# Staging query and key operands for attention: a column order that lets six transfers of 32 partitions replace twelve of 16

## The chip, the core and the metric

The kernel runs on one NeuronCore of a Trainium2 chip. Its engines are TensorE (PE), VectorE (DVE), ScalarE (ACT), GpSimd (POOL) and SyncE (SP, which here only issues DMA transfers). Sixteen DMA engines move data between HBM and SBUF. The metric is device microseconds of one execution; lower is better.

## What is computed

One transformer block with adaptive layer norm, in float32, for 4 sequences of 1024 tokens and a width of 512. The attention has 16 heads of 32 coordinates with rotary position coding (RoPE) on queries and keys, and the MLP has an inner width of 2048.

```python
mod = (_silu(L0_c) @ L0_wmod).reshape(L0_c.shape[0], 6, 1, -1)
...
h = _layernorm(x, axis=-1) * (1 + ca) + sa
x = x + ga * _L0_attn_ref(h, L0_attn_Wq, L0_attn_Wk, L0_attn_Wv, L0_attn_Wo)
h = _layernorm(x, axis=-1) * (1 + cb) + sb
x = x + gb * _L0_ffn_ref(h, L0_ffn_w_gate_up, L0_ffn_w_down)
...
q = _rope(split_heads(x @ Wq.T))
k = _rope(split_heads(x @ Wk.T))
scores = jnp.einsum('bhqd,bhkd->bhqk', q, k) / math.sqrt(dk)
scores = jnp.where(causal[None, None], scores, -jnp.inf)
attn = jax.nn.softmax(scores, axis=-1)
```

The order in which the host lays out the columns of Wq and Wk is free, as long as queries and keys share it: a score sums over the 32 coordinates of a head.

## The kernel before

The program has four stages, each a block of instruction streams that ends with a barrier: `project` (layer norm, q, k, v and RoPE), `attend`, `merge` (output projection and second layer norm) and `mlp`.

**The two parts of a number.** Each float32 operand of a product is held as a high and a low part, and a product is the sum hi*hi + hi*lo + lo*hi. For scores the three terms stand one above the other along the contraction: the query operand of a group of four heads holds the rows hi, hi, lo, and the key operand the rows hi, lo, hi. With 32 coordinates each, that is 96 partitions of 4 heads x 1024 tokens. Two more partitions of the query operand (rows 96 and 97) take the negated row maxima of the scores, so that the product comes out with the maximum already taken off.

**From project to attend through HBM.** `project` works on 8 tiles of 512 tokens. For each it makes q and k in four pieces (n = 0 and 1 are q, 2 and 3 are k), splits each into parts on ACT (`r_split`, line 493) and POOL, and stores them with `store_r` (line 303, two transfers of 512 KB) to HBM scratch tensors `q_hi`, `q_lo`, `k_hi` and `k_lo`, with one row of 1024 tokens for each coordinate of each head. ACT does not fill a buffer again until the store from it two pieces ago has landed. `stage_terms` (lines 162 to 169) brings the rows of one batch b and one group g of four heads back into SBUF. For each operand and term it issues two transfers, one for each half `a` of the coordinates: the even ones of the rotary pairs and the odd ones. Each moves 16 coordinates x 4 heads x 1024 tokens, 256 KB, to 16 partitions. Twelve such transfers, 3 MB, stage a group.

**Who stages when.** All of these transfers go through SP's one queue. `project` stages group (0, 0) before its last two tiles (line 316; the last tile's PE stream waits for it at line 619) and (0, 1) late in its last tile (line 288). `attend` starts with the value loads `attend_vs` and the staging of (0, 2) and (0, 3). It then goes through the groups (b, g) in order. A group's stream on SP is: the store of the previous group's second half of the context (`ctx`, line 837), `RowMaxima.store` for the following group (line 158, the two rows of maxima, called m rows below), then, when the group's last product has read its operands (`pv_done`), the staging of (b + 1, g) into the same buffers, its `attend_vs`, and the store of this group's first half of the context. So the m rows of the following group are issued after the staging which the previous group started.

**What PE does in a group.** While it multiplies out group (b, g) (line 891: logits, lines 907 and 923: values and sums), it also computes the scores of the following group for their row maxima (line 116), which DVE reduces. The first logits of the following group (line 891, step s = 0) wait until its m rows have landed (`m_stored`), and they stand in the PE stream ahead of the group's last values.

The host function `paired` orders the columns of Wq and Wk. Before, the row of `q_hi` counts as (batch, half of the groups, a, group within the half, head i, pair f): for one coordinate, the four heads of a group lie 16 rows apart. The RoPE tables `cos` and `sin` have 128 partitions and follow the same order.

Of the kernel before, what the change touches and what calls it, by code (L numbers as in the profile page):

```python
# [24 lines left out]
P = 128  # L25
B, S, D = 4, 1024, 512
H = 16
DK = D // H
HALF = DK // 2
# [6 lines left out]
HG = 4  # L36
# [5 lines left out]
DMA = 16  # L42
# [4 lines left out]
def raw(ap):  # L47

    return ap.bitcast(F32)
# [112 lines left out]
def stage_terms(sp, b, g, q, k, q_d, k_d, staged):  # L162

    for dst, src, order in ((q, q_d, (0, 0, 1)), (k, k_d, (0, 1, 0))):
        for term, part in enumerate(order):
            rows = src[part].rearrange("(b g a h i f) s -> b g h a f i s", b=B, g=2, a=2, h=2, i=HG)
            for a in range(2):
                at = term * DK + a * HALF
                sp.dma_start(raw(dst[at:at + HALF]), rows[b, g // 2, g % 2, a]).then_inc(staged, DMA)


def project(nc, top, x, wqkv, cT, wmod, cos, sin, ident_d, mask_d, q_d, k_d, v_d, gates, modc):
# [12 lines left out]
    with ExitStack() as ctx:  # L185
        def sb(name, shape, dt=F32):
            return ctx.enter_context(nc.sbuf_tensor(f"project_{name}", shape, dt))

        def sem(name):
            return ctx.enter_context(nc.semaphore(f"project_{name}"))  # L190


        w = [[sb(f"w{m}{part}", [P, KT, D], F32R) for part in "hl"] for m in "qkv"]
# [11 lines left out]
        g, sign, mag = mod_rows[:, 0:2], slots[1][:, 0:2, 0:P], slots[3][:, 0:2, 0:P]  # L205
# [7 lines left out]
        h = [[sb(f"h{u}{part}", [P, KT, TILE], F32R) for part in "hl"] for u in range(2)]  # L213
# [12 lines left out]
        ident_in, mask_loaded, staged, ones_set = sem("ident_in"), sem("mask_loaded"), sem("staged"), sem("ones_set")  # L226
# [28 lines left out]
        def _(sp):  # L255
# [24 lines left out]
            def tile(i, u, last):  # L280
                t = i * 2 + u
                if not last:
                    sp.wait_ge(xn_done, (t + 1) * SUB)
                    sp.dma_start(xt[u][:], x_t[t + 2]).then_inc(x_in[u], DMA)
                for n in range(4):
                    if last and u == 1 and n == 3:
                        sp.wait_ge(pair_done, NT * 4)
                        stage_terms(sp, 0, 1, top.second_q, top.second_k, q_d, k_d, top.second_staged)
                    store_r(i, u, n)
                to = v_d.rearrange("(b g u s p) c -> b u g p s c", b=B, g=2, u=2, s=SUB)  # L290
                for s in range(0, SUB, 2):
                    sp.wait_ge(v_out_done, t * SUB + s + 2 + CR_V)
                    for half in range(2):
                        sp.dma_start(to[i, u, half, :, s:s + 2], v_out[:, s:s + 2, half * D // 2:(half + 1) * D // 2]
                                     ).then_inc(v_stored, DMA)
# [18 lines left out]
            for i in range(2):  # L314
                sp.wait_ge(r_stored[i], 2 * DMA * (2 * 2 + 1))
            stage_terms(sp, 0, 0, top.q, top.k, q_d, k_d, staged)
            for u in range(2):
                tile(NT // 2 - 1, u, True)
# [233 lines left out]
        def _(pe):  # L552
# [11 lines left out]
            def rotary_pair(i, u, n, between=None):  # L564
                t = i * 2 + u
                pe.wait_ge(prod_done, t * 4 + n + 1)
                for a in range(2):
                    cols = (n % 2 * 2 + a) * P
                    for step in range(3 * KT):
                        (ws, hs), k = PASSES[step // KT], step % KT  # L570
                        last = nc.tensor.matmul(pair[n % 2][:, a], w[n // 2][ws][:, k, cols:cols + P], h[u][hs][:, k],
                                                start=(step == 0), stop=(step == 3 * KT - 1))
                        if a == 1 and step == 3 * KT - 1:
                            last.then_inc(pair_done, 1)
                        if between and k == KT - 1:
                            between()

            def value(i, u, s, between=None):
                t = i * 2 + u
                pe.wait_ge(v_out_done, t * SUB + s + 1)  # L580
                for step in range(3 * KT):
                    (hs, ws), k = PASSES[step // KT], step % KT
                    last = nc.tensor.matmul(v_ps[:, s % 2], h[u][hs][:, k, s * P:(s + 1) * P], w[2][ws][:, k],
                                            start=(step == 0), stop=(step == 3 * KT - 1))
                    if step == 3 * KT - 1:
                        last.then_inc(v_done, 1)
                    if between and k == KT - 1:
                        between()
# [17 lines left out]
            def last_tile(i, u):  # L606

                units = iter(range(len(top.UNITS)))

                def unit():  # L610
                    top.products(pe, 0, 0, next(units), turned, top.q, top.k)

                def two_units():
                    for n in [n for _, n in zip(range(2), units)]:
                        top.products(pe, 0, 0, n, turned, top.q, top.k)

                pe.wait_ge(h_lo_done, ((i * 2 + u) + 1) * KT + CR_HLO)
                pe.wait_ge(hf_done, NT * KT + CR_HF)
                pe.wait_ge(staged, 12 * DMA)
                pe.wait_ge(top.const_done, 2)  # L620
                for n in range(4):
                    rotary_pair(i, u, n, unit)
                for s in range(SUB - 1):
                    value(i, u, s, two_units)
                pe.wait_ge(ones_set, HG)
                top.turn(pe, 0, 0, turned)
                value(i, u, SUB - 1)
# [30 lines left out]
            for part in PARTS[1]:  # L658
                modulation(part)
            tile(NT // 2 - 1, 0, True)  # L660
            last_tile(NT // 2 - 1, 1)


# [35 lines left out]
def attend(nc, top, to_come, x, woT, gates, q_d, k_d, v_d, ctx_d):  # L699
# [62 lines left out]
    with ExitStack() as ctx:  # L762
# [6 lines left out]
        def sem(name):  # L769
            return ctx.enter_context(nc.semaphore(f"attend_{name}"))  # L770
# [24 lines left out]
        staged = [top.second_staged if g == 1 else sem(f"staged{g}") for g in range(NG)]  # L795
# [7 lines left out]
        c_stored = [sem(f"c_stored{c}") for c in range(CH)]  # L803

        CR_EXP, CR_PV, CR_OUT, CR_CN, CR_REC = RING, BUFS, 2, CH, 1
        STAGE = 12 * DMA

        def before(b, g):

# [15 lines left out]
        def _(sp):  # L825
# [4 lines left out]
            def stage(b, g):  # L830
                stage_terms(sp, b, g, qs[g], ks[g], q_d, k_d, staged[g])
                stage_v(b, g)
# [47 lines left out]
        def _(pe):  # L880
# [47 lines left out]
            def group(b, g, first, last):  # L928
                following = (b, g + 1) if g + 1 < NG else (b + 1, 0)
                final = last and g == NG - 1  # L930
                for s in range(NS):

                    for at, part in enumerate(ORDER):
# [10 lines left out]
                        if not final:  # L944
                            for n in SLOTS[s * PARTS + at]:
                                if n == 0:
                                    pe.wait_ge(staged[following[1]], (following[0] + (following[1] > 0)) * STAGE)
                                top.products(pe, *following, n, score, qs[following[1]], ks[following[1]])
# [967 lines left out]
def block_program(nc, x, wqT, wkT, wvT, woT, w_guT, w_downT, cT, wmod, cos, sin, ident, mask, out):  # L1916
    def scratch(name, shape):
        return nc.dram_tensor(name, shape, F32).ap()

    q_d = [scratch(f"q_{part}", [B * D, S]) for part in ("hi", "lo")]  # L1920
    k_d = [scratch(f"k_{part}", [B * D, S]) for part in ("hi", "lo")]
    v_d = scratch("v", [B * 2 * S, D // 2])
    ctx_d = scratch("ctx", [B * D, S])
    h_d = scratch("h", [NT * P, KT * TILE])
    x1_d = scratch("x1", [T, D])
    gates = scratch("gates", [B, 2, D])
    with nc.sbuf_tensor("modc", [P, 4, B, KT], F32) as modc, ExitStack() as feed_ctx:
        with nc.sbuf_tensor("mlp_third", [P, 2, TILE], F32) as third, nc.sbuf_tensor("mlp_hidden", [P, NJ, 2, TILE], F32) as hidden:
            pass
        with nc.psum_tensor("mlp_banks", [P, 8, TILE], F32) as banks:  # L1930
            pass
        with ExitStack() as ctx:
            top = RowMaxima(nc, ctx)
            project(nc, top, x, (wqT, wkT, wvT), cT, wmod, cos, sin, ident, mask, q_d, k_d, v_d, gates, modc)
            to_come = ForMerge(nc, ctx, top)
            attend(nc, top, to_come, x, woT, gates, q_d, k_d, v_d, ctx_d)
            feed = Feed(nc, feed_ctx, h_d, w_guT, third, hidden)
            merge(nc, top, to_come, banks, feed, x, ctx_d, x1_d, h_d, modc)
        mlp(nc, banks, feed, w_downT, gates, x1_d, out)
# [32 lines left out]
```

## Time and profile before

| | us |
|---|---|
| median of 3 runs | 2157.87 (2153.86 to 2160.99) |
| the profiled execution | 2158.4 |
| its span, first to last instruction | 2156.7 |
| PE busy | 2017.2 |
| POOL busy | 1055.9 |
| DVE busy | 1238.2 |
| ACT busy | 948.4 |

`project` takes the first 354 us, `attend` the time until about 975 us, and `merge` ends near 1160 us; the rest is `mlp`. All times "at" a point are from the start of the span. In the rows, SPq and ACTq are the streams that issue transfers; "out<-in" names destination and source. A DMA view counts packets by size: a packet is one contiguous run, and a packet of 4 bytes is the count that an engine adds to a semaphore when its share of a transfer is done. The KB of a transfer are of both kinds of memory alike, and its landing is the time from its issue to its last count.

### The profile page before, as it was taken

To read this page: it belongs to the slowest core of one execution; us is meant where nothing else is said; L and a number is where in the kernel's file an instruction comes from. 1 tells how busy PE (TensorE), PEld (TensorE's weight loads), DVE (VectorE), ACT (ScalarE), POOL (GpSimd) and SP (SyncE) were. 2 spreads that over 40 slices of the span, in tenths; PEclk is the share of its full clock that TensorE was granted. 3 is DMA by queue.
4 is the path that set the end of the run, shared out by engine and by line. 5 is a ranking of instruction groups with operands and counts; after the bars stand their busy time and mean duration, and the time that the engine had idled before them with its cause. 6 is when DMAs were issued, how large, how long until landed. Compare 5 with 4: busy or idle time off the path is not lost. (4 is left out here: it accounts for less than half of the span.)

```text
span 2156.7 us, 31852 instructions
## 1 busy us (share of the span) xinstructions
PE 2017.2 (94%) x10676; PEld 1475.5 (68%) x10676; DVE 1238.2 (57%) x1906; ACT 948.4 (44%) x1770; POOL 1055.9 (49%) x769
## 2 busy tenths in 40 slices
PE   6999986799999999999977999989999999989998
PEld 4888864355555555554866878868887788868786
DVE  6675754577776777774553555445555455455522
ACT  2222212355565555564654554344443454434532
POOL 4565541343343343445683456544465455654434
PEclk8999997899999999999998999999999999999999
DMA  7545649876886787512952212322132211422113
GB/s 278 196 172 195 147 163 168 125 104 102 114 122 95 107 117 97 111 51 86 348 197 74 72 48 75 108 73 74 50 105 87 79 50 55 131 69 67 46 40 108
DMA packets 178887, 242.80 MB, mean 113 GB/s; under 512 B 10256, under 2 KB 101680, under 8 KB 177712
## 3 DMA queue, kind: packets, MB, share of 16 engines
q1 hardware_dynamic: 172304, 231.37, 44.9%
q10 hardware_dynamic: 6432, 9.47, 1.3%
q8 instruction: 88, 1.44, 0.3%
q14 instruction: 63, 0.52, 0.1%
HBM read 164.77 MB, written 75.51 MB: 111 GB/s over the span
## 5 line engine op out<-in xcount | busy, mean ns | idle before, releaser
L1048 ACT ACTIVATE attend_probs<-attend_trans 128x512 f32<-128x512 f32 (+3 forms) x768 | 335.8, 492 | 281.9 <-PE attend_trans L891 278.9
L131 DVE TENSOR_REDUCE top_maxima<-attend_score 128x1 f32<-128x384 f32 (+3 forms) x330 | 196.6, 633 | 106.5 <-PE attend_score L122 106.2
L1090 POOL TENSOR_SCALAR_AFFINE_SELECT attend_probs<-attend_probs 128x512 f32<-128x512 f32 x128 | 81.5, 637 | 292.9 <-ACT attend_probs L1048 292.9
L131 DVE TENSOR_REDUCE top_first<-attend_score 128x1 f32<-128x512 f32 x240 | 155.4, 685 | 34.4 <-PE attend_score L116 33.9
L1595 PE MATMUL mlp_banks<-feed_rows_h,feed_w1h 128*128 128x512 f32 x448 | 142.4, 400 | 26.0 <-ACT mlp_hidden L1604 22.8
L907 PE MATMUL attend_acc<-attend_probs,attend_vs 128*32 128x512 f32 (+3 forms) x1536 | 164.3, 500 | 1.1 <-POOL attend_probs L1090 0.7
L1595 PE MATMUL mlp_banks<-feed_rows_h,feed_w0h 128*128 128x512 f32 x448 | 141.8, 398 | 14.0 <-ACT mlp_hidden L1604 13.1
L1500 POOL TENSOR_TENSOR feed_w1l<-mlp_sums,feed_w1h 128x768 fp32r<-128x768 f32 (+1 forms) x62 | 80.1, 1292 | 128.8 <-ACT feed_w1h L1494 128.8
L1500 POOL TENSOR_TENSOR feed_w0l<-mlp_sums,feed_w0h 128x768 fp32r<-128x768 f32 (+1 forms) x62 | 80.0, 1291 | 127.3 <-ACT feed_w0h L1494 127.3
L1595 PE MATMUL mlp_banks<-feed_rows_h,feed_w1l 128*128 128x512 f32 x448 | 140.9, 396 | 0.0
L1595 PE MATMUL mlp_banks<-feed_rows_l,feed_w1h 128*128 128x512 f32 x448 | 140.6, 396 | 0.0
L1595 PE MATMUL mlp_banks<-feed_rows_l,feed_w0h 128*128 128x512 f32 x448 | 139.9, 394 | 0.0
L1595 PE MATMUL mlp_banks<-feed_rows_h,feed_w0l 128*128 128x512 f32 x448 | 139.7, 393 | 0.0
L1748 ACT ACTIVATE mlp_hidden<-mlp_hidden 128x512 f32<-128x512 f32 x64 | 40.5, 634 | 221.2 <-DVE mlp_hidden L1820 221.2
L1824 DVE TENSOR_TENSOR mlp_third<-mlp_banks,mlp_third 128x512 f32<-128x512 f32 x64 | 44.3, 692 | 159.1 <-ACT mlp_third L1604 159.1
L1111 POOL TENSOR_TENSOR top_v_out<-attend_probs 128x2048 f32<-128x2048 f32 x16 | 73.5, 4595 | 95.0 <-ACT attend_probs L1048 95.0
L1595 PEld LDWEIGHTS mlp_banks<-feed_rows_h,feed_w1h 128*128 128x128 f32 x448 | 85.5, 193 | 46.7 <-issue 29.4
L1595 PEld LDWEIGHTS mlp_banks<-feed_rows_h,feed_w0h 128*128 128x128 f32 x448 | 85.5, 193 | 35.2 <-issue 17.6
L451 POOL TENSOR_TENSOR project_r_lo<-project_r,project_r_hi 128x1024 fp32r<-128x1024 f32 x32 | 76.9, 2402 | 51.3 <-ACT project_r_hi L493 51.3
L1723 PE MATMUL mlp_banks<-mlp_wd1h,mlp_hid1h 128*128 128x512 f32 x256 | 99.8, 390 | 0.0
L1723 PE MATMUL mlp_banks<-mlp_wd1h,mlp_hid1l 128*128 128x512 f32 x256 | 99.6, 389 | 0.0
L1723 PE MATMUL mlp_banks<-mlp_wd1l,mlp_hid1h 128*128 128x512 f32 x256 | 99.6, 389 | 0.0
(227 smaller groups left out, 5024.7 us busy)
## 6 DMA issues: line engine op xcount, KB each, us to landing
feed_raw<-w_guT SPq DMA_DIRECT2D x62, 512.0 KB, 4.5
mlp_wd_raw<-w_downT SPq DMA_DIRECT2D x64, 256.0 KB, 2.8
project_xt<-x SPq DMA_DIRECT2D x8, 1024.0 KB, 6.0
q_hi<-project_r_hi SPq DMA_DIRECT2D x16, 512.0 KB, 2.8
q_lo<-project_r_lo SPq DMA_DIRECT2D x16, 512.0 KB, 3.7
k_hi<-project_r_hi SPq DMA_DIRECT2D x16, 512.0 KB, 2.8
k_lo<-project_r_lo SPq DMA_DIRECT2D x16, 512.0 KB, 3.7
v<-top_v_out SPq DMA_DIRECT2D x32, 256.0 KB, 3.8
```

The costliest lines, as they stand in the source:

```text
L131: self.nc.vector.reduce_max(to, scored, AX.X).then_inc(self.unit_read, 1)
L451: nc.gpsimd.tensor_tensor(r_lo[n % 2][:], r[n % 2][:], raw(r_hi[n % 2][:]), ALU.subtract).then_inc(r_lo_done, 1)
L907: last = nc.tensor.matmul(acc[i * DK:(i + 1) * DK, 0, off:], vs[g][:, j, i * DK:(i + 1) * DK], probs[s % BUFS][:, i, off:], start=j == 0, ...
L1048: nc.scalar.activation(probs[s % BUFS][:, i, off:], trans[:, (s * HG + i) % RING, off:], ACT.Exp, scale=SCALE).then_inc(exp_done, 1)
L1090: nc.gpsimd.affine_select(block_, block_, [[0, HG], [1, P]], ALU.is_ge, 0.0, base=0, channel_multiplier=-1).then_inc(masked, 1)
L1111: nc.gpsimd.tensor_tensor(total[:], so_far[:], probs[s % BUFS][:], ALU.add).then_inc(added, 1)
L1500: self.nc.gpsimd.tensor_tensor(lo, source, raw(hi), ALU.subtract).then_inc(self.w_lo_done, 1)
L1595: last = self.nc.tensor.matmul(banks[:, j % 2 * 3 + bank], self.w[j % 2][ws][:, w_at, k], self.rows[hs][:, rows_at, k], start=which in (1, ...
L1723: last = nc.tensor.matmul(banks[:, s], hid_s[j % 2][hs][:, s // SUB, s % SUB * P:(s % SUB + 1) * P], wd[j % 2][ws][:], start=j == 0 and on ...
L1748: nc.scalar.activation(hidden[:, j, 0], hidden[:, j, 0], ACT.Silu).then_inc(silu1_done, 1)
L1824: nc.vector.tensor_tensor(third[:, j % 2], banks[:, j % 2 * 3 + 2], third[:, j % 2], ALU.add).then_inc(up2, 1)
```

## The change

The host orders the columns as (half of the groups, a, group within the half, pair f, head i), so that for one coordinate the four heads of a group lie in adjacent rows of HBM: 4 x 1024 floats, 16 KB, in one run. `stage_terms` then takes a whole term, both halves `a`, in one transfer to 32 partitions: six transfers of 512 KB instead of twelve of 256 KB. The rows of half a = 0 and of half a = 1 lie 512 KB apart in HBM, with the other group of the pair between them, so the source pattern of such a transfer is 2 x 16 runs of 16 KB; the destination pattern is 32 partitions of 16 KB. Before, both patterns were 16 x 4 runs of 4 KB. The two counts that wait for a staging fall from 12 to 6 transfers. The RoPE tables are permuted on the host and keep their size. No other instruction changes.

```diff
     for dst, src, order in ((q, q_d, (0, 0, 1)), (k, k_d, (0, 1, 0))):
         for term, part in enumerate(order):
-            rows = src[part].rearrange("(b g a h i f) s -> b g h a f i s", b=B, g=2, a=2, h=2, i=HG)
-            for a in range(2):
-                at = term * DK + a * HALF
-                sp.dma_start(raw(dst[at:at + HALF]), rows[b, g // 2, g % 2, a]).then_inc(staged, DMA)
+            rows = src[part].rearrange("(b g a h f i) s -> b g h a f (i s)", b=B, g=2, a=2, h=2, i=HG)
+            sp.dma_start(raw(dst[term * DK:(term + 1) * DK]).rearrange("p i s -> p (i s)"), rows[b, g // 2, g % 2]
+                         ).then_inc(staged, DMA)
...
-                pe.wait_ge(staged, 12 * DMA)
+                pe.wait_ge(staged, 6 * DMA)
...
-        STAGE = 12 * DMA
+        STAGE = 6 * DMA
...
-        return np.asarray(w).reshape(2, H // 2, HALF, 2, D).transpose(4, 0, 3, 1, 2).reshape(D, D)
+        return np.asarray(w).reshape(2, 2, HG, HALF, 2, D).transpose(5, 0, 4, 1, 3, 2).reshape(D, D)
...
-    angle = np.arange(S, dtype=np.float32)[:, None] * inv[None, :]
+    angle = np.arange(S, dtype=np.float32)[:, None] * inv[None, :].repeat(HG, axis=1)
...
-        "cos": np.tile(np.cos(angle).T, (P // HALF, 1)), "sin": np.tile(np.sin(angle).T, (P // HALF, 1)),
+        "cos": np.tile(np.cos(angle).T, (2, 1)), "sin": np.tile(np.sin(angle).T, (2, 1)),
```

On SP in the loop of `attend`, from the m rows of one group to those of the next, the stream was as follows. A row is the line, the destination and the source, and the steps of the destination; `second_q`, `top_q` and `top_k` are operand buffers of groups, `top_hi` and `top_lo` hold the m rows.

```order
L158 DMA second_q<-top_hi 1x32x128
L158 DMA second_q<-top_lo 1x32x128
L169 DMA top_q<-q_hi 16x4x1024 x4
L169 DMA top_q<-q_lo 16x4x1024 x2
L169 DMA top_k<-k_hi 16x4x1024 x2
L169 DMA top_k<-k_lo 16x4x1024 x2
L169 DMA top_k<-k_hi 16x4x1024 x2
L828 DMA attend_vs<-v 128x8x128
L837 DMA ctx<-attend_cn 128x512 x2
L158 DMA third_q<-top_hi 1x32x128
L158 DMA third_q<-top_lo 1x32x128
```

In the same place it now is:

```order
L158 DMA second_q<-top_hi 1x32x128
L158 DMA second_q<-top_lo 1x32x128
L167 DMA top_q<-q_hi 32x1x4096 x2
L167 DMA top_q<-q_lo 32x1x4096
L167 DMA top_k<-k_hi 32x1x4096
L167 DMA top_k<-k_lo 32x1x4096
L167 DMA top_k<-k_hi 32x1x4096
L827 DMA attend_vs<-v 128x8x128
L836 DMA ctx<-attend_cn 128x512 x2
L158 DMA third_q<-top_hi 1x32x128
L158 DMA third_q<-top_lo 1x32x128
```

Nothing changes its place: the m rows of `third_q` follow the staging of `top_q` and `top_k`, `attend_vs` and two context stores, as before. Only the staging itself has half as many transfers of another shape.

## Rows read from the trace of the kernel before

**Rows 1.** The page: busy time by engine, and the main DMA queue.

```profile
PE 2017.2 (94%) x10676; PEld 1475.5 (68%) x10676; DVE 1238.2 (57%) x1906; ACT 948.4 (44%) x1770; POOL 1055.9 (49%) x769
...
q1 hardware_dynamic: 172304, 231.37, 44.9%
```

**Rows 2.** Busy time by stretch (us from the span's start), columns in the first line.

```profile
core 0: us, PE busy (x) PEld busy (x) DVE busy (x) ACT busy (x) POOL busy (x), PEclk, DMA share, GB/s
...
354.00:416.00 62.00, 46.58 (x283) 25.00 (x283) 32.19 (x51) 24.13 (x54) 16.17 (x12) 0.80 0.93 152
416.00:855.00 439.00, 433.56 (x3080) 234.15 (x3072) 327.27 (x543) 251.28 (x573) 184.50 (x132) 1.00 0.77 107
```

**Rows 3.** DMA view, transfers: count, KB of one, median us to landing.

```profile
gates<-project_mod_rows SPq DMA_DIRECT2D x4, 4.0 KB
second_q<-top_hi SPq DMA_DIRECT2D x4, 16.0 KB, 2.1
```

**Rows 4.** DMA view, packets: 246.7 to 249.2 us, then 609.8 to 612.5 us.

```profile
DMA packets 48, 0.02 MB, mean 7 GB/s; under 512 B 16, under 2 KB 48, under 8 KB 48
...
DMA packets 96, 0.03 MB, mean 12 GB/s; under 512 B 32, under 2 KB 96, under 8 KB 96
```

**Rows 5.** DMA view: 1124.7 to 1127.3 us (two lines), 275 to 279, 2051 to 2054.

```profile
DMA packets 128, 1.05 MB, mean 403 GB/s; under 512 B 0, under 2 KB 0, under 8 KB 0
...
q1 hardware_dynamic: 128, 1.05, 97.4%
...
DMA packets 836, 1.61 MB, mean 402 GB/s; under 512 B 50, under 2 KB 50, under 8 KB 836
...
q8 instruction: 1, 0.02, 1.8%
```

**Rows 6.** DMA view, stagings: 251 to 274, 322.5 to 350.5, 357.5 to 409, 580 to 602.

```profile
DMA packets 942, 3.09 MB, mean 134 GB/s; under 512 B 185, under 2 KB 185, under 8 KB 939
...
DMA packets 1369, 3.77 MB, mean 135 GB/s; under 512 B 249, under 2 KB 313, under 8 KB 1369
...
DMA packets 5687, 8.22 MB, mean 160 GB/s; under 512 B 474, under 2 KB 4148, under 8 KB 5684
...
DMA packets 810, 2.68 MB, mean 122 GB/s; under 512 B 159, under 2 KB 159, under 8 KB 809
```

**Rows 7.** Timeline of SP from 609 us: start, duration, instruction, count.

```profile
609.65 1.38 SPq L158 DMA_DIRECT2D third_q<-top_lo  x1
616.35 1.84 SPq L169 DMA_DIRECT2D second_q<-q_hi  x4
618.28 0.84 SPq L169 DMA_DIRECT2D second_q<-q_lo  x2
...
622.12 0.40 SPq L828 DMA_DIRECT2D attend_vs<-v  x1
622.80 10.00 SPq L837 DMA_DIRECT2D ctx<-attend_cn  x1
```

**Rows 8.** Timelines of ACT, then PE: in brackets, idle time before and its releaser.

```profile
278.23 1.06 ACT L493 ACTIVATE project_r_hi<-project_r 128x1024 fp32r<-128x1024 f32 x1 [10.94 <-DMA q_lo<-project_r_lo]
...
279.82 2.08 PE L583 MATMUL v_ps<-project_wvh,project_h0h 128*128 128x512 f32 x4 [7.33 <-ACT top_v_out L500]
...
355.37 2.69 PE L891 MATMUL attend_trans<-top_q,top_k 98*128 98x512 f32 x5 [17.47 <-DVE attend_ones L970]
...
410.16 1.22 PE L891 MATMUL attend_trans<-second_q,second_k 98*128 98x512 f32 x2 [12.69 <-DMA second_q<-top_lo]
```

**Rows 9.** Timeline of SP: the ends of groups (0, 0) and (3, 0).

```profile
416.32 1.74 SPq L169 DMA_DIRECT2D top_q<-q_hi  x4
...
894.00 0.96 SPq L856 DMA_DIRECT2D slots<-x  x2
```

**Rows 10.** DMA view, 393 to 409 us: us to landing in the last column.

```profile
second_q<-top_hi SPq DMA_DIRECT2D x1, 16.0 KB, 14.8
second_q<-top_lo SPq DMA_DIRECT2D x1, 16.0 KB, 9.2
```

## The prediction, made before the changed kernel ran

> **What bounds the kernel now.** I read the page first: PE is busy for 2017 us of 2156.7, and the main DMA queue keeps the 16 engines busy for 45% of the span [rows 1]. So a cheaper transfer is worth something only where PE stands still for one. The table by stretches shows where that is: in the loop of `attend` (416 to 855 us) PE is busy 433.6 of 439 us, although DMA is busy 77% of the time; at the start of `attend` (354 to 416) it is busy 46.6 of 62 us, at a mean granted clock of 0.80 [rows 2]. The timelines name three waits of PE behind a staging [rows 8]. At 279.8 PE had stood for 7.3 us: it waited for ACT, and ACT had waited 10.9 us for a `q_lo` store that was queued behind the staging of (0, 0). At 355.4 it had stood 17.5 us, because `project` ends only when the stores behind the staging of (0, 1) have landed. At 410.2 it had stood 12.7 us for the m rows of (0, 1), which took 14.8 and 9.2 us to land behind the stagings of (0, 2) and (0, 3) [rows 10]; alone they take 2.1 us [rows 3]. These waits say two things. The queue is first in, first out: small transfers do not pass a staging. And staging is already close to the limit: in the loop it fills the DMA engines at 122 GB/s [rows 6], so 3.15 MB take 26 us of a group's 39.8 us ((894.00 - 416.32) / 12, [rows 9]). What happens to the time of one staging decides this case.
>
> **How many engines a transfer runs on.** This is what the new shape touches, and the trace has a transfer of the same kind. The four `gates` stores have a source of 4 partitions with 2 runs each and a destination of 8 runs of 512 B. Their stretch holds 48 packets: 32 of 512 B, and 16 smaller ones, the counts, which is 4 for each transfer [rows 4]. The m rows, 32 runs on both sides, give 32 counts for two transfers, 16 each [rows 4]. A transfer therefore does not always use 16 engines: one whose source steps 4 times outermost used 4, though its destination stepped 8 times. (The view also prints no landing time for `gates`, alone among these stores [rows 3].) The new staging's source steps 2 times outermost (the halves `a`, 512 KB apart) and its destination 32. Whether the smaller count, the source's count or a common divisor decides, the answer is 2 engines where there were 16.
> The Trainium skill, page "DMA: Bandwidth & Descriptors", section "Why a DMA increments its semaphore by 16 and not by 1", states the last of these: the number of engines is the largest up to 16 that divides the slowest dimensions of both patterns, which gives 4 for `gates`, as the trace has it, and 2 here. It adds that the hardware path takes the lowest-numbered engines, which no row here can show; by it all six transfers of a group would queue on the same two.
>
> **Price of a staging on two engines.** An engine at full rate: 128 packets of 8 KB fill 97.4% of 16 engines for 2.6 us, 0.3165 us a packet [rows 5], 25.9 GB/s. Half of a 512 KB transfer is 32 times 8 KB: 10.13 us. Six in a row on the same two engines: **60.8 us**, against 23 to 27 us now. Runs of 16 KB don't occur on this queue. The nearest row below is the 8 KB one; above, an instruction fetch of 16 KB took 1.8% of 16 engines in 3 us, 0.864 us [rows 5], which would make it 16 x 0.864 x 6 = 82.9 us. I take 60.8, the row of the same queue, and keep 82.9 for the range.
>
> **The sum, place by place.**
> Group (0, 0): 3.15 MB at 134 GB/s take 23.5 us [rows 6]; now 60.8. The wait for `q_lo` ended last there, so PE gets all of it: +37.3.
> Group (0, 1): 28 us for 3.77 MB [rows 6], of which 0.62 MB of other stores at 402 GB/s [rows 5] are 1.5, leave 26.5; now 60.8: +34.3, all on the path, since PE is through and waits for the end of `project` [rows 8].
> Groups (0, 2) and (0, 3), with the value loads: 51.5 us for 8.22 MB [rows 6]. After: 2 x 60.8, and the other 1.93 MB at 402 GB/s [rows 5], 4.8, together 126.4: +74.9. The m rows of (0, 1) are behind it [rows 10], and PE waits for them: all on the path.
> Together +146.5.
> The loop: here the cover is gone. A group's 39.8 us hide a staging of 26 us, but not one of 60.8. The m rows of the next group are issued 6.7 us before the next staging (616.35 - 609.65 [rows 7]), so some 33 us after the previous one, and then wait for the rest of it, for `attend_vs` and two `ctx` stores (1.05 MB, 2.6 us at 402 GB/s). Behind the m rows stand the next logits on PE, and behind those its last values, `pv_done`, and with it the next staging. From the first logits after such a wait to the next staging it was 416.32 - 410.16 = 6.2 us [rows 8, 9], in a stretch whose mean granted clock, 0.80, says that part of it ran below the upper level of 2.4 GHz [rows 2]. A group then takes 2.1 (issue and landing of the m rows alone [rows 3]) + 60.8 + 2.6 + 6.2 = 71.7 us. Twelve groups, from the end of (0, 0) to that of (3, 0), each start with a staging: 12 x (71.7 - 39.8) = +382.8. The last three groups stage nothing and cost what they did.
> Costs of nothing: the RoPE tables and stores keep their shapes. SP issues six transfers at about 0.66 us instead of twelve at 0.43 (1.84 / 4, [rows 7]), 1 us less in a stream that then waits for PE; uncovered it would be 1 us a group. `merge` and `mlp` are untouched.
> Sum: 146.5 + 382.8 = +529.3 us on the profiled execution's 2158.4, which lies 0.5 us above the median shown: **2688 us**.
>
> **Rivals.**
> *Spread after all (faster).* The transfers use 16 engines, or successive ones use different pairs side by side. What speaks for it: 4 KB packets now crawl (122 GB/s with all engines busy, where 2 KB loads to 128 partitions reach 402 [rows 5, 6]), which looks like 16 partitions being too narrow a target, so 32 would give up to 244 GB/s, 12.9 us a group. The three waits would shrink: by 7.3 (of 10.6 saved, no more than PE stood), by 14.1 of 17.5, and by 12.7 of 20.9 [rows 8]. The loop gains nothing, as its staging is hidden. 2158.4 - 34 = 2124. Against it stand the four counts of `gates` [rows 4]; it holds if the staging transfers show more than two counts, or if their packets overlap more than two deep.
> *Two engines, slow long runs.* At 82.9 us a staging, 16 groups cost 22.1 more each: +354, 3042. For it: the only 16 KB packets. Against: they are another queue's, with another target, and the 8 KB packets of the main queue keep the full rate [rows 5].
> *Two engines, but the m rows pass.* Then only the rate of staging binds: a group costs 60.8 + 2.6 = 63.4, 8.3 less in twelve groups: 2588. Against: [rows 10].
>
> **How the numbers follow.** Two engines at the row's rate, with the queue in order: 0.65. Slow long runs, in part or whole: 0.13. The m rows pass: 0.06. Spread after all: 0.15. Something that leaves the time as it is: 0.01. The predicted time is that of the first, 2688. The range takes in the first three (0.84): 2585 to 3060; the spread is left out. A difference of 0.3%, 6 us, is about what can be told from none here. Faster by more 0.15, within it 0.01, slower 0.84.
>
> **What would show it.** In the changed profile, each staging transfer should leave 2 counts, packets of 16 KB near 0.62 us, DMA busy near 2/16 during a staging with some 52 GB/s, and landings of the last transfers of a group near 60 us. The start of a group's staging should recur every 72 us, and PE should wait some 25 to 30 us in each of twelve groups for a `top_lo` transfer. `attend` should start near 425 us. The prediction is wrong if transfers land within about 20 us, if the loop's period stays near 40, or if packets take over 0.8 us.

## The result, and the profile after

The changed kernel takes **2694.4 us** (median of 4, 2692.05 to 2695.98), the kernel before 2159.3 beside it (4 runs, 2153.86 to 2160.99): a ratio of 1.2478 [1.2452, 1.2503], 535 us more. The prediction was 2688 (2585 to 3060). The profiled execution took 2692.05 us, with a span of 2690.2, which is 533.5 more than before.

The page, where [rows 1] stood before:

```profile
PE 2048.1 (76%) x10676; PEld 1486.4 (55%) x10676; DVE 1238.6 (46%) x1906; ACT 948.9 (35%) x1770; POOL 1056.7 (39%) x769
...
q1 hardware_dynamic: 160208, 231.36, 25.2%
```

The same compute instructions and the same bytes, with 12,096 packets fewer; the DMA engines are busy less, not more, and every compute engine only has a smaller share of a longer span. The time is waiting, but for a small part. The stretches of the start and of the loop of `attend` show where (us, busy time of each engine, granted clock, DMA share, GB/s; [rows 2] before):

```profile
249.00:425.00 176.00, 79.12 (x349) 63.41 (x347) 52.95 (x85) 16.98 (x23) 42.79 (x25) 0.73 0.25 96
425.00:560.00 135.00, 47.30 (x295) 26.16 (x294) 32.83 (x52) 25.69 (x59) 16.16 (x12) 0.65 0.18 63
560.00:1420.00 860.00, 496.45 (x3301) 263.25 (x3299) 355.99 (x591) 271.16 (x617) 199.59 (x142) 0.77 0.17 60
```

The loop, in which PE was busy 99% of the time before, has it busy 58% of 860 us, with the DMA engines at 17% of their time. PE's mean granted clock there fell from 1.00 to 0.77, so part of its work now ran below the upper level of 2.4 GHz. That adds to PE's busy time (150 ns a matmul against 141) and, as is worked out further down, some 2 us a group to the end. The rest is PE's waiting for data in every group. Its waits (total us, times, longest):

```profile
PE attend_trans L890 <- DMA second_q<-top_lo: 174.2, 4, 86.3
PE attend_trans L890 <- DMA attend_qs<-top_lo: 93.2, 3, 31.5
PE attend_trans L890 <- DMA top_q<-top_lo: 92.3, 3, 31.1
PE attend_trans L890 <- DMA third_q<-top_lo: 88.3, 3, 30.8
```

Thirteen waits for the m rows: one of 86.3 us at the start, where 12.69 stood in [rows 8], and twelve of up to 31.5 in the loop, where the longest such wait before was 0.5. The staging itself, in the DMA view of 658 to 688 us (packets, bytes, rate; then the queue with its share of 16 engines):

```profile
DMA packets 105, 1.61 MB, mean 54 GB/s; under 512 B 6, under 2 KB 6, under 8 KB 6
...
q1 hardware_dynamic: 104, 1.61, 12.6%
```

98 packets of 16 KB make some three transfers (32 packets each), and there are 6 counts: two for each transfer. 12.6% of 16 engines is 2.0 engines. A packet takes 0.126 x 16 x 30 / 98 = 0.617 us. (Over the whole run, the trace's packet records have a median of 0.613 and a mean of 0.634 for the 16 KB packets of this queue.) Before, the staging ran at 122 GB/s [rows 6].

Where the time went, between the same events before ([rows 8, 9]) and after. ACT's first `r_split` behind the staging of (0, 0), `attend`'s first logits and the first logits of group (0, 1) stand so now (start, duration, instruction; in brackets the idle time before it and its releaser):

```profile
312.94 1.06 ACT L492 ACTIVATE project_r_hi<-project_r 128x1024 fp32r<-128x1024 f32 x1 [46.82 <-DMA q_lo<-project_r_lo]
...
423.87 2.69 PE L890 MATMUL attend_trans<-top_q,top_k 98*128 98x512 f32 x5 [51.01 <-DVE attend_ones L969]
...
552.67 1.22 PE L890 MATMUL attend_trans<-second_q,second_k 98*128 98x512 f32 x2 [86.34 <-DMA second_q<-top_lo]
...
696.19 1.22 PE L890 MATMUL attend_trans<-attend_qs,attend_ks 98*128 98x512 f32 x2 [30.60 <-DMA attend_qs<-top_lo]
```

On SP, the first staging of the loop, a whole group of it (its staging from first to last transfer, and what follows), and the end of group (3, 0) (start, duration, instruction, count):

```profile
558.25 1.40 SPq L167 DMA_DIRECT2D top_q<-q_hi  x2
...
629.87 1.40 SPq L167 DMA_DIRECT2D second_q<-q_hi  x2
...
633.27 0.61 SPq L167 DMA_DIRECT2D second_k<-k_hi  x1
633.93 16.79 SPq L827 DMA_DIRECT2D attend_vs<-v  x1
650.76 39.13 SPq L836 DMA_DIRECT2D ctx<-attend_cn  x2
689.94 0.57 SPq L158 DMA_DIRECT2D attend_qs<-top_hi  x1
690.54 0.59 SPq L158 DMA_DIRECT2D attend_qs<-top_lo  x1
701.69 0.70 SPq L167 DMA_DIRECT2D third_q<-q_hi  x1
...
1428.41 0.96 SPq L855 DMA_DIRECT2D slots<-x  x2
```

| | before | after | more |
|---|---|---|---|
| ACT behind the staging of (0, 0) | 278.23 | 312.94 | +34.7 |
| first logits of `attend` | 355.37 | 423.87 | +33.8 beyond that |
| first logits of group (0, 1) | 410.16 | 552.67 | +74.0 beyond that |
| end of (0, 0), first staging of the loop | 416.32 | 558.25 | -0.6 beyond that |
| twelve groups, to the end of (3, 0) | 477.7 | 870.2 | +392.5 |
| the rest of the span | | | -0.9 |

A group takes 870.2 / 12 = 72.5 us where it took 39.8.

### The profile page after: what moved, and what is told of

It is laid out like the page before. It is cut to its first block and busy times, and to the rows that moved or that the text cites. A ratio compares the mean times of both kernels' runs of the same rounds, so it can differ in the third digit from the quotient of the medians.

```text
span 2690.2 us, 31700 instructions
## 1 busy us (share of the span) xinstructions
PE 2048.1 (76%) x10676; PEld 1486.4 (55%) x10676; DVE 1238.6 (46%) x1906; ACT 948.9 (35%) x1770; POOL 1056.7 (39%) x769
## 5 line engine op out<-in xcount | busy, mean ns | idle before, releaser
L890 PE MATMUL attend_trans<-second_q,second_k 98*128 98x512 f32 (+3 forms) x192 | 66.1, 390 | 174.2 <-DMA second_q<-top_lo 174.2
L1095 POOL TENSOR_TENSOR attend_cn<-attend_out,attend_rec 128x512 f32<-128x512 f32 x32 | 44.7, 1397 | 342.4 <-DMA ctx<-attend_cn 335.5
L890 PE MATMUL attend_trans<-top_q,top_k 98*128 98x512 f32 (+3 forms) x192 | 67.5, 399 | 145.8 <-DMA top_q<-top_lo 92.3
L906 PE MATMUL attend_acc<-attend_probs,attend_vs 128*32 128x512 f32 (+3 forms) x1536 | 173.9, 528 | 1.1 <-POOL attend_probs L1089 0.7
L890 PEld LDWEIGHTS attend_trans<-second_q,second_k 98*128 98x128 f32 x192 | 34.2, 201 | 191.4 <-DMA second_q<-top_lo 116.9
L890 PE MATMUL attend_trans<-attend_qs,attend_ks 98*128 98x512 f32 (+3 forms) x192 | 66.1, 396 | 94.3 <-DMA attend_qs<-top_lo 93.2
L890 PE MATMUL attend_trans<-third_q,third_k 98*128 98x512 f32 (+3 forms) x192 | 64.9, 382 | 88.3 <-DMA third_q<-top_lo 88.3
L890 PEld LDWEIGHTS attend_trans<-top_q,top_k 98*128 98x128 f32 x192 | 35.7, 208 | 162.9 <-issue 116.7
```

Source lines behind the costliest of these rows:

```text
L890: nc.tensor.matmul(trans[:, (s * HG + i) % RING, off:], ks[g][:, i, j * P:(j + 1) * P], qs[g][:, i, c * TILE + off:(c + 1) * TILE], start= ...
L906: last = nc.tensor.matmul(acc[i * DK:(i + 1) * DK, 0, off:], vs[g][:, j, i * DK:(i + 1) * DK], probs[s % BUFS][:, i, off:], start=j == 0, ...
L1095: nc.gpsimd.tensor_tensor(cn[c][:], out[c][:, 0], rec[c][:], ALU.mult).then_inc(cn_done, 1)
```

## The experiments

**Theory.** The number of engines that serve a staging follows from the outermost step of its source, 2 in the changed kernel; that alone costs the time. **Rivals.** The 16 KB runs are slow; six large transfers spread worse than twelve smaller ones for their size or number; 32 partitions take what 16 did. Besides, is it the m rows behind the staging that hold PE, or the rate of the staging alone?

### The source walked in another order: pair f outermost

Six transfers, 32 partitions, 16 KB runs and the same host order as in the changed kernel. Only the order in which the source's rows are walked differs: 16 steps outermost instead of 2. The coordinates land in another order on the partitions, the same for queries and keys.

```diff
-rows = src[part].rearrange("(b g a h f i) s -> b g h a f (i s)", b=B, g=2, a=2, h=2, i=HG)
+rows = src[part].rearrange("(b g a h f i) s -> b g h f a (i s)", b=B, g=2, a=2, h=2, i=HG)
```

> The changed kernel with one thing different: each staging transfer walks its source pairs first and halves second (16 x 2 runs of 16 KB), so the operand's partitions hold the same coordinates in another order, for q and k alike. Still six transfers of 32 partitions. Theory (the source's outermost count sets the number of engines): 16 counts per transfer, a staging in about 13 us (32 partitions taking twice the 122 GB/s of 16), groups every 39 to 40 us again, the three waits at the start shortened, about 2124 us. Rival (long runs or few large transfers are slow in themselves, whatever the order): a staging stays near 60 us, groups every 72 us, about 2690 us.

Measured: **2120.69 us** (2118.81 to 2122.65), 0.9822 [0.98, 0.9845] of the kernel before. One letter moved turns a loss of 25% into a gain of 1.8%. Of the kernels measured here only one more, that of 32 partitions alone below, comes as low (2122.07 us). The DMA view from 582 to 592 us:

```profile
DMA packets 197, 2.18 MB, mean 218 GB/s; under 512 B 64, under 2 KB 64, under 8 KB 64
...
q1 hardware_dynamic: 197, 2.18, 102.9%
```

All sixteen engines, and 64 counts for some four transfers. PE's first logits of `attend` come 21.3 us earlier than in [rows 8] (355.37), where the prediction's rival had 7.3 + 14.1 = 21.4. The sum fits better than its terms do: the wait in the line below fell by 11.8 us, from 17.47 to 5.66.

```profile
334.09 2.69 PE L890 MATMUL attend_trans<-top_q,top_k 98*128 98x512 f32 x5 [5.66 <-DVE attend_ones L969]
```

The loop, with PE already full before, gains nothing: a staging starts at 540.17 and the next at 579.42, 39.3 us apart. So runs of 16 KB, 32 partitions and six transfers harm nothing; two engines do.

### Twelve transfers of 16 partitions on two, four and eight engines

The changed kernel's host order and runs of 16 KB, but as many transfers and partitions as before. The sixteen pairs of a half are split into steps f and e, and e is walked outermost: e = 2, 4 and 8 in three kernels.

```diff
-rows = src[part].rearrange("(b g a h f i) s -> b g h a f (i s)", b=B, g=2, a=2, h=2, i=HG)
-sp.dma_start(raw(dst[term * DK:(term + 1) * DK]).rearrange("p i s -> p (i s)"), rows[b, g // 2, g % 2]
-             ).then_inc(staged, DMA)
+rows = src[part].rearrange("(b g a h f e i) s -> b g h a e f (i s)", b=B, g=2, a=2, h=2, e=4, i=HG)
+for a in range(2):
+    at = term * DK + a * HALF
+    sp.dma_start(raw(dst[at:at + HALF]).rearrange("p i s -> p (i s)"), rows[b, g // 2, g % 2, a]).then_inc(staged, DMA)
...
-                pe.wait_ge(staged, 6 * DMA)
+                pe.wait_ge(staged, 12 * DMA)
...
-        STAGE = 6 * DMA
+        STAGE = 12 * DMA
```

**e = 2.**

> The new column order, but twelve transfers of 16 partitions as in the kernel before; the source of each is walked as 2 x 8 runs (even pairs, then odd ones). Theory: two engines again, 12 x 8 packets of 16 KB at 0.611 us on each, 59 us a staging, groups every 72 us, about 2690 us. Rival (six large transfers of 32 partitions are what costs): with twelve smaller ones the time goes back to about 2160 us.

Measured: 2692.22 us (2687.31 to 2692.98), 1.2466 [1.243, 1.2501], the time of the changed kernel. DMA view, 660 to 686 us:

```profile
DMA packets 96, 1.40 MB, mean 54 GB/s; under 512 B 10, under 2 KB 10, under 8 KB 10
...
q1 hardware_dynamic: 95, 1.39, 12.6%
```

The loss comes with half the transfer's size, twice the number and half the partitions: none of these is its cause.

**e = 4.**

> The same twelve transfers, walked as 4 x 4 runs. Theory: four engines, 29.3 us a staging. That is a little longer than the 23.5 to 26.5 us of the kernel before at the start (about +20 us over three places), and in the loop just about hidden: 2.1 + 29.3 + 2.6 + 6.2 = 40.2 us against 39.8, 0 to +8 us. About 2185 us. Rival (run length, not engines): about 2690 us, as with two.

Measured: 2214.78 us (2207.62 to 2219.65), 1.0255 [1.0221, 1.0289], 30 us above the expectation. The rate is what four engines give (626 to 636 us):

```profile
DMA packets 82, 1.07 MB, mean 107 GB/s; under 512 B 16, under 2 KB 16, under 8 KB 16
...
q1 hardware_dynamic: 80, 1.05, 24.8%
```

The start costs 25.9 us (first staging of the loop at 442.26) where some 20 were expected. The larger miss is the loop: from there to the staging at 912.02, eleven groups, 42.7 us each instead of some 40.2. One group on SP and then PE:

```profile
610.45 3.12 SPq L169 DMA_DIRECT2D top_q<-q_hi  x4
...
620.28 21.29 SPq L837 DMA_DIRECT2D ctx<-attend_cn  x2
642.81 0.59 SPq L158 DMA_DIRECT2D third_q<-top_hi  x1
...
654.39 3.13 SPq L169 DMA_DIRECT2D second_q<-q_hi  x4
...
648.09 1.22 PE L891 MATMUL attend_trans<-third_q,third_k 98*128 98x512 f32 x2 [1.85 <-DMA third_q<-top_lo]
```

SP stands 21 us in the issue of two `ctx` stores. PE gets its m rows 37.6 us after the staging's issue (648.09 - 610.45), and the next staging starts 6.3 us later: 3.6 more than the 34.0 expected for the first of these. By the packet records this staging takes 31.5 us (612.7 to 644.1), not 29.3, and packets of the stores and m rows go on until 647.2.

PE's waits for the m rows come to only 16.8 us in these eleven groups, which together take some 32 us longer than before. The other half is PE itself, busy 450 us in 470 where it did as much work in 434 of 439 before ([rows 2]; columns as there):

```profile
442.00:912.00 470.00, 450.06 (x3074) 240.20 (x3071) 327.25 (x543) 252.15 (x573) 184.62 (x132) 0.96 0.29 100
```

In the 6.3 us behind the wait of 1.85 us shown, the granted clock was 0.50, the lower level of 1.2 GHz. So even a staging that very nearly fits a turn costs twice: PE waits for a short time, and then works at the lower clock.

**e = 8.**

> The twelve transfers of 16 partitions of the new column order, walked as 8 x 2 runs: eight engines. If only the number of engines set the time of a staging: 96 packets of 0.611 us over eight engines per transfer pair, 14.7 us a staging, about 2130 us. If 16 partitions bind as well (122 GB/s): 26 us, about 2160 us. Theory takes the second.

Measured: 2161.78 us (2155.75 to 2170.78, 10 runs), 1.0012 [0.9995, 1.0029]. DMA view, 580 to 586 us:

```profile
DMA packets 68, 0.74 MB, mean 123 GB/s; under 512 B 23, under 2 KB 23, under 8 KB 23
...
q1 hardware_dynamic: 68, 0.74, 52.3%
```

Eight engines give the 122 GB/s that sixteen gave before. From 2 to 4 engines the rate doubles (54, 107); from 4 to 8 it only rises to 123. With eight engines the median 16 KB packet takes 1.08 us where it took 0.613 with two or four. Above four engines something else binds, and the next two experiments show what.

### Long runs alone

The new host order, twelve transfers of 16 partitions, 16 pairs outermost: only the runs are longer than in the kernel before, 16 KB instead of 4. The edit is to the changed kernel.

```diff
-sp.dma_start(raw(dst[term * DK:(term + 1) * DK]).rearrange("p i s -> p (i s)"), rows[b, g // 2, g % 2]
-             ).then_inc(staged, DMA)
+for a in range(2):
+    at = term * DK + a * HALF
+    sp.dma_start(raw(dst[at:at + HALF]).rearrange("p i s -> p (i s)"), rows[b, g // 2, g % 2, a]).then_inc(staged, DMA)
...
-                pe.wait_ge(staged, 6 * DMA)
+                pe.wait_ge(staged, 12 * DMA)
...
-        STAGE = 6 * DMA
+        STAGE = 12 * DMA
```

> The new column order with the twelve transfers of 16 partitions of the kernel before: 16 runs of 16 KB each, walked pair by pair, so 16 engines. Theory (16 partitions are the narrow target, run length is not): all engines busy at about 122 GB/s, 26 us a staging, within 0.5% of 2159 us. Rival (the gain of the six transfers walked pairs first came from 16 KB runs): faster, about 2120 us.

Measured: 2153.17 us (2149.57 to 2159.86, 12 runs), 0.9971 [0.9956, 0.9985]. DMA view, 578 to 590 us:

```profile
DMA packets 192, 1.57 MB, mean 131 GB/s; under 512 B 96, under 2 KB 96, under 8 KB 96
...
q1 hardware_dynamic: 192, 1.57, 104.2%
```

Longer runs are worth 122 to 131 GB/s and 0.3%, at the edge of what can be told from none.

### 32 partitions alone

The kernel before, with its host order and its runs of 4 KB. Each term goes in four transfers, one for each head, to 32 partitions: 24 transfers of 128 KB.

```diff
-rows = src[part].rearrange("(b g a h i f) s -> b g h a f i s", b=B, g=2, a=2, h=2, i=HG)
-for a in range(2):
-    at = term * DK + a * HALF
-    sp.dma_start(raw(dst[at:at + HALF]), rows[b, g // 2, g % 2, a]).then_inc(staged, DMA)
+rows = src[part].rearrange("(b g a h i f) s -> b g h i f a s", b=B, g=2, a=2, h=2, i=HG)
+for i in range(HG):
+    sp.dma_start(raw(dst[term * DK:(term + 1) * DK, i]), rows[b, g // 2, g % 2, i]).then_inc(staged, DMA)
...
-                pe.wait_ge(staged, 12 * DMA)
+                pe.wait_ge(staged, 24 * DMA)
...
-        STAGE = 12 * DMA
+        STAGE = 24 * DMA
```

> The old column order; each term comes in four transfers, one a head, of 16 x 2 runs of 4 KB to 32 partitions (24 transfers of 128 KB a group, 16 engines each). Theory (32 partitions are what makes a staging fast): staging well above 122 GB/s, 13 to 17 us a group, about 2122 us; the price of 24 issues at 0.6 us, 14 us of SP a group, hides in SP's waits. Rival (long runs or fewer transfers are what makes it fast): near 122 GB/s, about 2159 us or a little more for the issues.

Measured: 2122.07 us (2120.15 to 2124.86), 0.982 [0.9801, 0.9839]: the gain of the first experiment, without long runs and with four times as many transfers. DMA view, 582 to 590 us:

```profile
DMA packets 570, 1.57 MB, mean 196 GB/s; under 512 B 190, under 2 KB 190, under 8 KB 569
...
q1 hardware_dynamic: 569, 1.55, 66.8%
```

So with eight engines or more the partitions bind: 122 to 131 GB/s into 16, 196 to 218 into 32, the longer runs at the upper end of each. The Trainium skill, page "SBUF — State Buffer", section "Door 1: The DMA port swizzle (why `[64,N]` ≈ `[32,N]`)", lays this to ports that serve certain partitions, and gives 104 GB/s for partitions 0 to 15 and 189 for 0 to 31 in transfers of 1 MiB. The step between these two of the Trainium skill is a factor of 1.8; here it is 1.6 (4 KB runs) to 1.7 (16 KB runs). The 16-partition figures here are above that of the Trainium skill, and the measurement decides; that two transfers to neighbouring sixteens overlap in part would account for it, which was not tried. That ports are the reason is not shown by a run here; that 32 partitions take more than 16 is.

### The m rows on another queue

The changed kernel with its two engines, but the m rows' stores leave SP's stream for ACT's. They thus pass the staging and SP's own waiting.

```diff
-                if not (last and g == NG - 1):
-                    top.store(sp, *following, qs[following[1]])
...
-                    exps(*((b, g + 1) if g + 1 < NG else (b + 1, 0)), 0)
+                    following = (b, g + 1) if g + 1 < NG else (b + 1, 0)
+                    top.store(act, *following, qs[following[1]])
+                    exps(*following, 0)
```

> The changed kernel, two engines a staging, with the m rows in the loop issued from ScalarE's queue instead of SP's, ahead of ScalarE's exponentials for the following group's first step. Theory (PE waits for m rows that stand behind the staging on SP): the rows land about 2.5 us after their issue although a staging is under way; then only the rate of staging is left, 60 to 64 us a group instead of 72.6, about 2590 us. Rival (rows wait on the two busy engines whatever their queue): no change, about 2694 us.

Measured: 2592.95 us (2590.67 to 2598.23), 1.2009 [1.1976, 1.2042]. Stagings start 63.3 us apart ((1242.69 - 609.77) / 10), where the prediction's rival had 63.4. The m rows from ACT's queue do land beside a staging, the first as soon as was expected, the second later (transfers of the whole span: count, KB, median us to landing):

```profile
top_q<-top_hi ACTq DMA_DIRECT2D x4, 16.0 KB, 2.4
...
top_q<-top_lo ACTq DMA_DIRECT2D x4, 16.0 KB, 7.3
```

Taking the m rows out of SP's stream is thus worth 72.5 - 63.3 = 9.2 us a group, although PE still waits for the second of them, up to 8.2 us at a time. What is left, 23.5 a group over the kernel before, goes with the rate of the staging: in these 633 us the 16 KB packets alone (10 x 96 on each of the two engines, 0.629 us on average) take 95% of the time, and SP waits for a semaphore only once, for 0.8 us. And a new wait took the old one's place on the way (total us, times, longest):

```profile
PE attend_acc L904 <- POOL attend_probs L1089: 162.9, 13, 60.9
...
POOL attend_cn L1095 <- DMA ctx<-attend_cn: 339.9, 12, 83.1
```

POOL's normalisation of a context half waits for a `ctx` store, and the mask that PE needs stands behind it on POOL. So a first transfer freed from SP's stream moves the waiting to the next one that is left in it.

## Why the prediction was right, and where it was off

**What bounds the kernel before.** Confirmed by the two kernels that stage faster: each gains 38 us. With f outermost 36.3 of them are there when the loop's first staging starts (379.98 against 416.32), where the three waits promised 34, and the loop keeps its period.

**Two engines.** Confirmed: two counts a transfer, 2.0 engines, 54 GB/s against 52 foretold. What was left open there, whether the source's count, the smaller count or a common divisor decides, stays partly open, because in every kernel the source's count was no larger than the destination's and divided it. Outermost steps of 2, 4, 8 and 16 gave 54, 107, 123 and 131 GB/s into 16 partitions. The rule that the prediction drew on (the Trainium skill, page "DMA: Bandwidth & Descriptors", section "Why a DMA increments its semaphore by 16 and not by 1") fits the counts of all of them. The same section of the Trainium skill has the lowest-numbered engines taken, and the trace agrees in that transfers in a row shared their engines: those of a staging held 2.0 engines, not up to twelve. Which two, no run here shows.

**Price of a staging.** Foretold at 60.8 us by the 8 KB row. By the packet records the sixteen stagings span 60.0 to 62.2 us from the first 16 KB packet to the end of the last: the median packet of 0.613 us alone would make 58.8, but some last up to 2.6 us, and the mean is 0.634. That is 25.8 GB/s an engine for the 25.9 of the row. The slow-run rival (82.9) fell with that.

**The start.** +141.9 for +146.5. Place by place +34.7, +33.8 and +74.0 against 37.3, 34.3 and 74.9; then 5.6 us instead of 6.2 from the first logits to the next staging. By the packet records, the staging of (0, 0) grew from 24.6 to 60.2 us, that of (0, 1) from 26.5 to 60.6, and those of (0, 2) and (0, 3) together from 47.5 to 121.6: by 35.5, 34.1 and 74.1. So in all three places nearly all of the growth reached PE, as foretold. Of the 2.6 us by which the first term was too large, 1.1 are the staging before, priced at 23.5, and 0.6 the one after, priced at 60.8; the remaining 0.9 is not accounted for.

**The loop, the step that missed in its mechanism.** 72.5 us a group for 71.7, +392.5 for +382.8: a sum close to the truth over an account that was wrong in one place. The prediction had the m rows "issued 6.7 us before the next staging, so some 33 us after the previous one", and then standing in the DMA queue. They stood on SP. It issued the six transfers of a staging in 4 us, then stayed 16.8 us in the issue of `attend_vs` and 39.1 in that of two `ctx` stores, and issued the m rows 60.1 us after the staging (689.94 - 629.87). They then landed in 2.4 and 5.6 us (shown further down), where the first of them alone takes 2.1 [rows 3]. [Rows 7] already had such an issue of 10.0 us, which the prediction did not use. It is not a semaphore that SP waits for: its waits of that kind from 560 to 1420 us are these (total us, times, longest):

```profile
SPq L167 <- PE attend_acc L922: 117.6, 11, 11.6
SPq L836 <- POOL attend_cn L1095: 3.0, 1, 3.0
```

The first of these is the wait for `pv_done` ahead of a staging, after the m rows. Since the end is the same whether a store waits behind the staging or in front of the queue, the sum held by and large; that this error cost nothing is luck.

**Terms of the loop.** To the first logits 66.3 us (696.19 - 629.87) against 65.5. The DMA views of 631.3 to 692.5 and of 692.5 to 695.5 us show the parts:

```profile
DMA packets 1470, 4.13 MB, mean 67 GB/s; under 512 B 82, under 2 KB 1052, under 8 KB 1276
...
DMA packets 160, 0.13 MB, mean 42 GB/s; under 512 B 10, under 2 KB 128, under 8 KB 160
```

In the first view 194 packets are not under 8 KB: the 192 of the staging and two of the instruction queues. By the records those of the staging start 1.5 us after its issue and take 61.0 us, for 60.8 foretold. In the second, the small packets of `attend_vs`, `ctx` and the m rows that were still to come take 3.0 us, for 2.6; 0.8 us later PE starts. So the cost of two engines, the largest term, was sized well. The twelve groups average 0.7 us more than this one of 71.8 (701.69 - 629.87).

**The clock behind the wait.** From the first logits to the next staging 5.5 us (701.69 - 696.19), against 6.2. The granted clock was 0.58 in these 5.5 us, after PE had stood for 30.6, and 0.50 in the 6.2 of the kernel before, after it had stood for 12.7. In the loop of the kernel before PE hardly stood, the granted clock was 1.00, and the same stretch took 3.6 us, from this line to the staging at 616.35 [rows 7]:

```profile
612.76 0.72 PE L891 MATMUL attend_trans<-third_q,third_k 98*128 98x512 f32 x2 [0.25 <-ACT attend_probs L1048]
```

So some 2 us of the 32.7 that a group lost are the lower clock. The prediction's 6.2, taken from behind a wait, already held this cost.

**"Small transfers do not pass a staging".** True of the kernel before, where a staging holds every engine. With two engines it is true only of the last count. In the DMA view of 629.5 to 692 us the rate in 40 equal slices, and three landings (last column), read:

```profile
GB/s 0 31 31 63 52 52 52 52 52 52 63 63 52 52 223 144 42 63 52 52 52 52 52 58 63 42 63 52 52 52 52 52 52 63 42 63 52 52 202 215
...
attend_vs<-v SPq DMA_DIRECT2D x1, 512.0 KB, 60.6
...
attend_qs<-top_hi SPq DMA_DIRECT2D x1, 16.0 KB, 2.4
attend_qs<-top_lo SPq DMA_DIRECT2D x1, 16.0 KB, 5.6
```

In the fifteenth and sixteenth slices, 651.4 to 654.5 us, right after SP has issued `attend_vs`, 171 and 92 GB/s come on top of the staging's 52: 0.41 MB in two slices of 1.56 us, most of the 0.52 MB of `attend_vs`. Yet its landing takes 60.6 us, and the two engines are the ones still at work.

**Signs foretold.** Counts, packet, DMA share and period came as named; PE's waits in the loop were up to 31.5 us where 25 to 30 were named, and `attend` started at 423.87 for 425. The landings near 60 us can't be read for the staging itself, as the view prints none for transfers on two engines; `attend_vs` behind it took 60.6.

**Rivals.** Spread over all engines did not happen in the changed kernel, but its time, 2124, is that of the kernel with f outermost (2120.69); its rate was too high, 218 for 244. The m rows' passing was priced at 2588 and measured, when they were taken out of SP's stream, at 2592.95.

**Slips in its figures.** 1.84 / 4 is 0.46 us an issue and not 0.43, and the 0.66 of the new ones stands on no row; 4.06 / 6 = 0.68 was measured, and neither matters. In the rival of the spread, 26.5 - 12.9 gives 13.6 for the second wait and not 14.1, half a microsecond in 2124.

## What to carry to other kernels

Before merging transfers, write down the outermost step of both sides: here a source of 2 x 16 runs ran on two of sixteen engines, and walking the same rows as 16 x 2 gave 2120.69 us instead of 2694.4. A destination of 32 partitions took 196 to 218 GB/s where 16 took 122 to 131, and the length of a run and the number of transfers mattered little beside that. A staging that a loop hides is free only while everything that is issued behind it, up to the data that the bottleneck engine waits for, still fits the turn: on four engines a staging of 31.5 us made a turn of 39.8 us one of 42.7. Past that point, price the whole turn, and the lower clock behind each wait.

## What the runs showed unexpectedly

SP itself stood still in the issue of transfers while the few engines of a staging had work and the others were idle or nearly so: 16.8 and 39.1 us in the issue of three transfers with two engines, 21.3 us in that of two with four. In the kernel before, the issue of one `ctx` store also took up to 12.3 us; during the 10.0 of [rows 7] all sixteen engines were busy. Which limit makes it stand (so many packets, transfers or counts that an engine may have ahead of it) was not tried and is open.
